# Row maxima written to PSUM by ScalarE ahead of the score products

**Profiler page.** One profiled execution on the slowest core, in us unless ns is written; L12 is line 12 of the kernel. 1 busy time (PEld: TensorE's weight loads), 2 busy tenths in 40 slices (PEclk: granted clock), 3 DMA queues, 4 the chain that ended last, 5 costly groups with the idle time before them and its releaser, 6 DMA issues.

```text
span 794.8 us, 12554 instructions
## 1 busy us (share of the span) xinstructions
PE 702.0 (88%) x4712; PEld 447.2 (56%) x4712; DVE 455.9 (57%) x1120; ACT 334.8 (42%) x500; POOL 286.8 (36%) x196
## 2 busy tenths in 40 slices
PE   1877699999999996889998999999999978778993
PEld 1564346555555543579974566555565535365883
DVE  7789885666666506566644755666656123647224
ACT  1642374555555552232216754444544432422330
POOL 4223270222220000112304787878788850002110
PEclk9999768999999998899999999999999988757998
DMA  9501000000000002103140001011100001000220
GB/s 241 116 1 38 27 1 1 13 2 13 14 13 14 13 12 80 54 0 107 65 105 0 21 22 32 1 32 33 34 2 12 13 13 54 0 2 26 64 69 12
DMA packets 24040, 27.30 MB, mean 34 GB/s; under 512 B 9011, under 2 KB 15643, under 8 KB 23987
## 3 DMA queue, kind: packets, MB, share of 16 engines
q1 hardware_dynamic: 23986, 26.59, 12.0%
HBM read 26.13 MB, written 0.28 MB: 33 GB/s over the span
## 4 chain that ended last, share of the span: by engine, by line
PE 72%; DVE 20%; ACT 3%; issue 3%; POOL 1%; DMA 1%; SPq 0%; DVEq 0%; ACTq 0%
PE PS L1720 19%; PE PS L1700 16%; PE PS L1670 8%; PE PS L1858 7%; PE PS L1843 7%; DVE mx L1162 3%; PE PS L1443 2%; PE PS L1451 2%; PE PS L1514 2%; DVE outs L1187 2%; PE PS L1465 1%; PE PS L1732 1%; PE PS L1433 1%; PE PS L1815 1%; DVE hat L1000 1%
## 5 line engine op out<-in xcount | busy, mean ns | idle before, releaser
L1162 DVE TENSOR_REDUCE mx<-PS 128x1 f32<-128x500 f32 (+2 forms) x352 | 210.7, 647 | 105.1 <-PE PS L1670 104.8
L855 ACT ACTIVATE P<-PS 125x896 f32<-125x896 f32 x192 | 170.6, 917 | 171.0 <-PE PS L1700 156.8
L1670 PE MATMUL PS<-Kh,Qh 64*128 64x500 f32 (+1 forms) x448 | 123.9, 375 | 5.1 <-DVE mx L1162 2.4
L653 POOL TENSOR_TENSOR sums<-sums,P 125x896 f32<-125x896 f32 x48 | 101.2, 2109 | 35.7 <-ACT P L855 33.8
L683 POOL TENSOR_TENSOR wl<-we,wh 128x1024 fp32r<-128x1024 f32 (+1 forms) x16 | 30.0, 1881 | 215.8 <-DVE wh L1257 215.8
L1670 PEld LDWEIGHTS PS<-Kh,Qh 64*128 64x128 f32 x448 | 70.4, 193 | 66.4 <-issue 33.3
L1700 PE MATMUL PS<-Ql,Kh 64*125 64x448 f32 x384 | 98.7, 402 | 0.0
L1720 PE MATMUL PS<-P,craw 125*64 125x448 f32 x384 | 82.8, 552 | 0.0
L1720 PE MATMUL PS<-P,XX 125*64 125x448 f32 x384 | 82.6, 552 | 0.0
L1700 PE MATMUL PS<-Qh,Kh 64*125 64x448 f32 x384 | 82.6, 369 | 0.0
L1700 PE MATMUL PS<-Qh,Kl 64*125 64x448 f32 x384 | 78.7, 372 | 0.5 <-DMA Qh<-negT 0.5
(11 more groups left out here) (227 smaller groups left out, 966.1 us busy)
## 6 DMA issues: line engine op xcount, KB each, us to landing
we<-in_W SPq DMA_DIRECT2D x16, 256.0 KB, 2.7
rden<-inverses SPq DMA_DIRECT2D x28, 112.0 KB, 2.7
Y<-in_ctxT SPq DMA_DIRECT2D x8, 375.0 KB, 3.0
we<-in_gp SPq DMA_DIRECT2D x8, 256.0 KB, 2.7
we<-in_up SPq DMA_DIRECT2D x8, 256.0 KB, 3.1
we<-in_dp SPq DMA_DIRECT2D x8, 256.0 KB, 2.6
craw<-in_ctx SPq DMA_DIRECT2D x1, 2016.0 KB
wA<-in_a_li SPq DMA_DIRECT2D x3, 256.0 KB, 18.4
```

Source lines behind the costliest of these rows:

```text
L653: pool.tensor_tensor(sums[:, m % 2], sums[:, m % 2], P[:, 1, :, t, :], ALU.add).then_inc(pair_added, 1)
L855: sc.activation(P[:, n % 2, h2, :, :], PS[0:KP, 2 * h2:2 * h2 + 2, 0:HALF], ACT.Exp, scale=scale) \
L1162: v.tensor_reduce(dst, src, AX.X, ALU.max).then_inc(max_read[t], 1)
L1670: ins = pe.matmul(PS[:, max_bank(call, b, m, t), k * n:(k + 1) * n], q[:, r * 128:(r + 1) * 128], Kh[64 * t:64 * t + 64, b % 3, o:o + n], ...
```

**Timings so far.**

- median of 3 runs: 798.56 us (796.91 to 800.53)
- the profiled execution's own time, its span: 796.51 us, 794.8 us
- busy PE, DVE, ACT, POOL: 88%, 57%, 42%, 36% of the span
- chain that ended last, by engine: PE 72%, DVE 20%, ACT 3%, issue 3%
- chain, largest lines: L1720 19%, L1700 16%, L1670 8%
- 520 to 560 us, in the second cross attention: busy PE, DVE, ACT, POOL: 39.32, 26.23, 18.65, 34.19 of 40 us, granted clock 1.00

**Task.**

```python
def _L1_xattn_ref(q, kv, Wq, Wk, Wv, Wo, bo):
    ...
    scale = HEAD_DIM ** (-0.5)
    qh = (q @ Wq).reshape(B, N, NUM_HEADS, HEAD_DIM).transpose(0, 2, 1, 3)
    kh = (kv @ Wk).reshape(B, M, NUM_HEADS, HEAD_DIM).transpose(0, 2, 1, 3)
    vh = (kv @ Wv).reshape(B, M, NUM_HEADS, HEAD_DIM).transpose(0, 2, 1, 3)
    scores = jnp.einsum('bhnd,bhmd->bhnm', qh, kh) * scale
    attn = jax.nn.softmax(scores, axis=-1)
    out = jnp.einsum('bhnm,bhmd->bhnd', attn, vh)
    out = out.transpose(0, 2, 1, 3).reshape(B, N, INNER)
    return out @ Wo + bo
```

**Patch.** For units 4 to 11 of each batch of the second cross attention the fourth product is left out. The row maxima of a batch are stored to DRAM and loaded again onto 125 partitions (`seed_row`). ScalarE copies the half that a unit needs into its two banks, after each odd exponential for the two units that come next, and the first score product adds onto it instead of starting anew; it waits for that copy. Units 0 to 3 and the first cross attention stay as they were.

```diff
--- before.py
+++ after.py
@@ -29,6 +29,7 @@
 QUARTER = HALF // 2
 LEAD = 3
 AHEAD = 6
+SEEDED_FROM = 4
 FIRST = 2
 
 
@@ -40,6 +41,16 @@
 
 MAX_BANKS = (((4, 5), (7, 4)), ((5, 7), (4, 5)), ((4, 5), (4, 5)),
              ((7, 4), (5, 7)), (None, (4, 5)), ((7, 4), (5, 7)))
+
+
+def is_seeded(call, u):
+
+    return call == 1 and u % UNITS >= SEEDED_FROM
+
+
+def seeds_up_to(u):
+
+    return u // UNITS * (UNITS - SEEDED_FROM) + u % UNITS - SEEDED_FROM + 1
 
 
 def max_bank(call, b, m, t):
@@ -102,6 +113,7 @@
             return ctx.enter_context(nc.semaphore(name))
 
 
+        maxima = nc.dram_tensor("maxima", (HQ,), f32, kind="Internal").ap()
         inverses = nc.dram_tensor("inverses", (HQ,), f32, kind="Internal").ap()
         PS = ctx.enter_context(nc.psum_tensor("PS", [128, 8, 512], f32))
 
@@ -235,6 +247,7 @@
 
         w_q1, w_k1, w_v1 = wA[:, 0:512], wA[:, 512:1024], wA[:, 1024:1536]
         w_a1 = [wA[:, 1536:2048], wA[:, 2048:2560], wA[:, 2560:3072]]
+        seed_row = li2x[0:KP, 0:HQ]
         w_a2 = [li2x[:, 0:512], li2x[:, 512:1024], li2x[:, 1024:1536]]
         w_qL1 = wA[:, 0:1024]
         w_oL1 = wA[:, 1024:2048].rearrange("p (c n) -> p c n", c=8)
@@ -257,6 +270,9 @@
         inverses_stored = sem("inverses_stored")
         rden_loaded = sem("rden_loaded")
         mrow_loaded = sem("mrow_loaded")
+        maxima_stored = sem("maxima_stored")
+        seed_loaded = sem("seed_loaded")
+        seeded = sem("seeded")
         y_loaded = [sem("y_loaded_0"), sem("y_loaded_1")]
         out_stored = sem("out_stored")
         out_ready = sem("out_ready")
@@ -436,6 +452,16 @@
                     sp.dma_start(dst.rearrange("a h q -> a (h q)").rearrange("a (r p) -> a r p", p=128).bitcast(f32),
                                  negT[:, :].bitcast(f32)).then_inc(mrow_loaded, 16)
 
+            def spread_maxima(b):
+
+                if b:
+                    sp.wait_ge(seed_loaded, 16 * b)
+                sp.dma_start(maxima.rearrange("(r p) -> r p", p=128), negT[:, :].bitcast(f32)).then_inc(maxima_stored, 16)
+                sp.wait_ge(maxima_stored, 16 * b + 16)
+                if b:
+                    sp.wait_ge(seeded, seeds_up_to(UNITS * b - 1))
+                sp.dma_start(seed_row, maxima.partition_broadcast(KP)).then_inc(seed_loaded, 16)
+
             def spread_inverses(b, call):
 
                 g = b + (BATCH - 1) * call
@@ -526,12 +552,14 @@
             load_y(0)
             load_y(1)
             max_row(0, 1)
+            spread_maxima(0)
             for b in range(BATCH - 1):
                 if b + 2 < BATCH:
                     load_y(b + 2)
                 if b:
                     spread_inverses(b - 1, 1)
                 max_row(b + 1, 1)
+                spread_maxima(b + 1)
             spread_inverses(BATCH - 2, 1)
 
             load_experts(1)
@@ -868,6 +896,14 @@
                         sc.wait_ge(dcol_inverted, b + BATCH - 1)
                     sc.activation(dstage[:, :], PS[:, 7, 0:QUARTER], ACT.Identity).then_inc(d_moved, 1)
 
+                def seed(u):
+                    h2 = u % 2
+                    sc.wait_ge(seed_loaded, 16 * (u // UNITS + 1))
+                    sc.wait_ge(p_ready, first + u - 1)
+                    sc.activation(PS[0:KP, 2 * h2:2 * h2 + 2, 0:HALF],
+                                  seed_row[:, h2 * HALF:(h2 + 1) * HALF].unsqueeze(1).broadcast_to([KP, 2, HALF]),
+                                  ACT.Identity).then_inc(seeded, 1)
+
                 exp(0)
                 exp(1)
                 for k in range(UNITS * BATCH):
@@ -878,6 +914,10 @@
                         move_denominators(b - 1)
                     if k + 2 < UNITS * BATCH:
                         exp(k + 2)
+                    if k % 2:
+                        for u in (k + 3, k + 4):
+                            if u < UNITS * BATCH and is_seeded(call, u):
+                                seed(u)
                     if b + 2 < BATCH:
                         if call == 0 and at in (5, 9):
                             keys(b + 2, (5, 9).index(at))
@@ -1171,6 +1211,8 @@
                     v.wait_ge(negT_ps, g + 1)
                     if g:
                         v.wait_ge(mrow_loaded, 32 * g)
+                    if call == 1 and b:
+                        v.wait_ge(maxima_stored, 16 * b)
                     v.tensor_copy(negT[:, :], PS[0:HQ_TILES, 4, 0:128]).then_inc(negT_ready, 1)
 
                 def invert(b):
@@ -1614,7 +1656,8 @@
                 ins.then_inc(kt_ps, 1)
 
             def cross(call):
-                TERMS = 3 + call
+                def terms(u):
+                    return 3 if call == 0 or is_seeded(call, u) else 4
 
                 def first_queries():
 
@@ -1690,7 +1733,9 @@
                             pe.wait_ge(q_copied, HEADS * (call + 1))
                         else:
                             pe.wait_ge(ql_ready, HEADS * (call + 1))
-                    if n == 0 and u + UNITS * BATCH * call >= 2:
+                    if n == 0 and is_seeded(call, u):
+                        pe.wait_ge(seeded, seeds_up_to(u))
+                    elif n == 0 and u + UNITS * BATCH * call >= 2:
                         pe.wait_ge(p_ready, u + UNITS * BATCH * call - 1)
                     if u % UNITS == 0 and n == (1, 3)[call]:
                         pe.wait_ge(mrow_loaded, 32 * (g + 1))
@@ -1700,12 +1745,13 @@
                         ins = pe.matmul(PS[0:KP, 2 * h2 + t, 0:HALF],
                                         lhs[0][64 * t:64 * t + 64, lhs[1], i * KP:(i + 1) * KP] if lhs
                                         else one_rows[64 * t:64 * t + 64, :],
-                                        q_half(q, t, b if lhs else b % 2, h2), start=n == 0, stop=n == TERMS - 1)
-                    if n == TERMS - 1:
+                                        q_half(q, t, b if lhs else b % 2, h2), start=n == 0 and not is_seeded(call, u), stop=n == terms(u) - 1,
+                                        skip_group_check=is_seeded(call, u))
+                    if n == terms(u) - 1:
                         ins.then_inc(sc_ps, 1)
 
                 def score(u):
-                    for n in range(TERMS):
+                    for n in range(terms(u)):
                         score_term(u, n)
 
                 def weigh(k):
@@ -1774,13 +1820,13 @@
                         score_term(first, 0, (1, 0))
                     maximum_half(2 * n, 1)
                     if not last:
-                        for j in range(1, TERMS):
+                        for j in range(1, terms(first)):
                             score_term(first, j)
-                        for j in range(TERMS - 1):
+                        for j in range(terms(second) - 1):
                             score_term(second, j)
                     maximum_half(2 * n + 1, 0)
                     if not last:
-                        score_term(second, TERMS - 1, (1, 0))
+                        score_term(second, terms(second) - 1, (1, 0))
                     maximum_half(2 * n + 1, 1)
                     if call == 1 and n >= 3 and n % 2:
                         denominators(n // 2 - 1)
```

**Predicted.** ScalarE's 4.0 us loop of exponentials and copies was taken to bound the second cross attention's iterations. Batch changes summed to about -2 us, leaned to -3 us as copies may prove shorter: 795.5 us, range 788.5 to 802.

**Effect.** Faster: a run takes 1.2% less time than it did.

The kernel after took 790.15 us as the median of 4 runs (786.52 to 798.44), beside 798.78 us before: ratio 0.9878, 95% interval 0.9833 to 0.9923. Three later measurements of the same kernel gave 0.9914 (0.9872 to 0.9957), 0.9921 (0.9873 to 0.9968) and 0.9927 (0.9890 to 0.9964). The ratios leave out runs over 1.5% above a kernel's fastest, of which after had six and before none, so the means over all runs are the fairer numbers: 793.3 us for 32 runs of after and 798.8 us for 68 of before, 5.5 us less with a standard error of 0.9.

What follows compares the result with a forecast made beforehand.

Steps and rivals of the forecast that it cites:

- 64 terms: Second cross attention: row-maximum products dropped from 8 of 12 units per batch, 0.20 us each on TensorE, together worth 13 us.
- A copy costs as much as an exponential: Second cross attention: each of 64 ScalarE copies of 125x896 priced like an exponential of that shape, 0.92 us, together 59 us.
- The loop over two exponentials, a copy and the scores: Second cross attention, per iteration: 1.1 us from score release to exponential, two exponentials 1.96, copy 0.92, together 4.0 us.
- By iteration +0.2, -0.36, +0.15, +0.25, -0.4 us: Changes in the five iterations per batch that the copies touch: about -0.15 us in six batches, up to -0.9 in batch 6.
- The copy of Kh: Second cross attention, fourth touched iteration: a 0.82 us copy now stands in the ScalarE loop, so the iteration grows by 0.25 us.
- The last batch, without maxima on TensorE: Last batch of the second cross attention: no maxima on TensorE there, so it gains nothing.
- The loads of the maxima: Second cross attention: loads of the stored row maxima should come early enough; no cost was counted.
- Nothing outside the loop: Stages other than the second cross attention: the forecast sum had no term for them.

**Why the prediction was right or wrong.**

The prediction was 795.5 us (788.5 to 802), a gain of 2 to 3 us, all in the loop of the second cross attention. That loop goes through 8 batches of 6 iterations, one for each pair of key tiles; in each batch four iterations lose the fourth products of their scores, which had added the row maximum, and ScalarE's copies take their place. The median was 790.15 us, inside the range, and the gain larger than forecast.

**The dropped products had occupied TensorE for 13 us, and the loop became 1.8 us shorter**: 194.66 and 194.74 us in two profiles of before, 192.79 to 193.06 in four of after. **The cause is VectorE's reading of two banks.** It held three of the four relieved iterations at their old length, and with ScalarE's copies left out altogether it held them just the same (25.4 us a batch with and without them, 25.8 before the change).

A further 2.0 us were found in the stages behind the loop, where TensorE spent less time at its lower clock in each of the four profiles (the stretch took 146.6 us on average against 148.6, of which 41 to 49 and 56 at the lower level). The rest of the 5.5 us between the means of all runs, 1.7 us with an error of 0.9, is left over. It could only lie ahead of the loop, and the profiles don't show it there: that stretch took 451.5 and 453.2 us in two profiles of before, and 450.3, 450.4, 452.0 and 457.9 in four of after. Whether the change has a share in it stays open, and so does why the clock behind the loop falls later. Dropping the products didn't bring a gain outside the loop by itself: with the copies left out too, the mean of ten runs was 4.7 us below before (error 0.9), and the loop alone was 4.8 us shorter. The first pair of medians, 8.6 us apart, caught more of the scatter.

- *TensorE sets the pace, and 64 terms are worth 13 us if it stays the limit.* The worth is right: with ScalarE's copies left out and VectorE's reductions taken over half of the keys, leaving out the terms shortened the loop by 12.6 us. TensorE didn't stay the limit, and even before the change it wasn't everywhere: reductions over half of the keys made the loop of the kernel before 4.0 us shorter.
- *A copy costs as much as an exponential, 0.92 us.* Right: 918 against 917 ns.
- *The loop over two exponentials, a copy and the scores takes 4.0 us and holds the iterations.* This is the step that failed. With all copies left out and the terms still dropped, batches 1 to 5 took 25.4 us, exactly as with the copies. What held them was VectorE: the products for the next batch's maxima alternate between two banks, and the last of them can't start before VectorE has reduced the first ones, 1.84 us after the iteration's start. In the kernel before, the fourth products had filled that time. The ScalarE loop does exist, as a second hold: with the reductions halved the four iterations took 3.90 us on average, and 3.76 with the copies left out too. Its length was a little over-estimated, as two exponentials took 1.77 us where both ran back to back, not the 1.96 read where the second had waited for its scores.
- *By iteration +0.2, -0.36, +0.15, +0.25, -0.4 us.* Only the last was right (3.91 to 3.50 us): that iteration has one group of maxima in place of two, so no bank to wait for. The others stayed within 0.04 us in batches 1 to 6 of the first pair of profiles, but for batch 2, where a late load of the row maxima moved 0.6 us from the first of them into the iteration ahead of it. The sum of 1.8 us for the loop came out at the measured 1.8 us by luck: batches 1 to 5 were to give 0.15 us each and gave 0.4 to 0.5, batch 6 gave 0.5 in place of up to 0.9, and batch 0 lost 0.9.
- *The copy of Kh stands in the loop and costs.* Wrong: the iteration concerned took 4.34 us before, 4.34 with the copies and 4.33 without them. ScalarE had the first copy ready 0.7 us before TensorE came for it.
- *The last batch, without maxima on TensorE, gains nothing.* Right in size: 17.1 us before, 16.8 to 17.3 after, 15.5 with the copies left out. There ScalarE was the limit; 0.4 to 0.6 us in three of four profiles was its wait for the load of the maxima, and without that wait the batch took 16.8.
- *The loads of the maxima are early enough.* Wrong in batch 0, where ScalarE waited 1.3 to 1.5 us for the broadcast load and the first iteration took 5.2 to 5.4 us in place of 3.9, and in three of four profiles in batch 7, as said. In batches 1 to 6 ScalarE never waited for them.
- *Nothing outside the loop.* The sum had no term for it, and 2.0 us of the gain were measured there. So the median lay inside the range for reasons that the prediction didn't have.

All runs taken together agree with a small gain at equal clock. A common line through them (4.4 us of time for 0.01 of mean clock, each kernel with its own offset) puts after 2.1 us below before, with an error of 0.3. What the means differ by beyond that goes with granted clock, 0.931 on average for after and 0.923 for before.

The Trainium skill ("ScalarE: Activation LUTs", section "What ACT_TABLE_LOAD costs") states that back-to-back activations overlap by about 93 ns. The trace comes near: two copies of 918 ns took 1.75 to 1.77 us, an overlap of 0.07 to 0.09 us. The Trainium skill ("TensorE: Matmul & The Clock Gate", Part 1, "What's actually happening") states that the clock has just two levels, and that how many products run at the lower one differs from run to run. The profiles agree: the first 120 us had a mean granted clock of 0.86 in one profile of after and 0.78 in another.

**What to carry to other kernels.**

Before taking work from the busiest engine, list for each iteration every hand-over that this work hides, and not just those that the new work adds: the removed product was the cover for another engine's reading of two banks, and three of four savings went there. A run with both the old work and its replacement left out tells at once whether the replacement is what limits (here it took the same 25.4 us a batch), and one that relieves the other suspect as well shows what stands behind it. And where the total moves by more than the stage that was changed, compare the other stages' durations and clocks in several profiles of both kernels before the change gets the credit.

**What the hardware showed unexpectedly.**

- TensorE's clock behind the loop took nearly the same course in each profile of one kernel (from the loop's last products with the context to the end 148.6 us in both of before, 146.8 to 147.0 in three of four of after), while ahead of the loop it scattered. Between kernels that differ only in this cross attention, that stretch ran from 144.4 us (copies left out and reductions over half of the keys) to 149.5 us (copies left out).
- ScalarE wrote 125 x 896 elements from SBUF to PSUM, each source element read twice, in 0.918 us, as fast as an exponential of that shape the other way.
